# The first layer's row factor read from a PSUM bank that ACT fills, with y1 in one bank

## The diff under test

ScalarE copies each chunk's x_row into a new PSUM bank, row_ps, and the first layer's products read their row factor from it. The copy for the chunk after the next is placed at step 4 of a round, and it waits for the last product that read the bank. The bank comes from y1, which goes from two banks to one, so that TensorE waits for the relus of the chunk before at each chunk's first matmul; the direct relu moves from step 7 to step 6 of a round, and for chunk 0 ahead of the rounds. The load of x_row now waits for the copy and no longer for the product.

```diff
--- before
+++ after
@@ constants
-YBUF = 2
+Y2BUF = 2
-MOVE_SQUARES_AT, COPY_SWAPPED_AT, RELU_HIDDEN_AT, RELU_DIRECT_AT = 6, 3, 5, 7
+MOVE_SQUARES_AT, COPY_SWAPPED_AT, RELU_HIDDEN_AT, RELU_DIRECT_AT, COPY_ROW_AT = 6, 3, 5, 6, 4
-SQUARE_FIRST_AT, RELU_DIRECT_FIRST_AT = 1, 3
+SQUARE_FIRST_AT = 1
@@ banks
-        y1, y2 = ps("y1", [P, YBUF, C]), ps("y2", [P, YBUF, C])
+        y1, y2 = ps("y1", [P, C]), ps("y2", [P, Y2BUF, C])
+        row_ps = ps("row_ps", [P, C])
@@ sync
-                    sp.wait_ge(s_prod, step.n + 1)
+                    sp.wait_ge(s_row_ps, step.chunk + 1)
                     load_row(ahead)
@@ tensor
-                return (y1 if step.layer == 1 else y2)[:, step.chunk % YBUF, :]
+                return y1[:, :] if step.layer == 1 else y2[:, step.chunk % Y2BUF, :]
...
-                if step.first() and step.layer == 1 and step.chunk >= YBUF:
-
-                    pe.wait_ge(s_hidden_ps, 2 * (step.chunk - YBUF + 1))
-                    pe.wait_ge(s_hidden, step.chunk - YBUF + 1)
-                    pe.wait_ge(s_direct, 2 * (step.chunk - YBUF + 1))
+                if step.first() and step.layer == 1 and step.chunk:
+
+                    pe.wait_ge(s_hidden_ps, 2 * step.chunk)
+                    pe.wait_ge(s_hidden, step.chunk)
+                    pe.wait_ge(s_direct, 2 * step.chunk)
@@ scalar
+            def copy_row(chunk):
+
+                act.wait_ge(s_row[chunk % XBUF], loaded(chunk))
+                if chunk:
+                    act.wait_ge(s_prod, LAST_OF[1, chunk - 1].n + 1)
+                act.activation(row_ps[:, :], x_row[:, chunk % XBUF, :], ACT.Copy).then_inc(s_row_ps, 1)
...
+            copy_row(0)
             square_alone(0)
...
+            copy_row(1)
             round_w2(0)
             relu_hidden(0)
+            relu_direct(0)
             for step in STEPS[T1 // PAIR:]:
...
-                if step.round == 0 and step.at == RELU_DIRECT_FIRST_AT:
-                    relu_direct(0)
...
+                if step.at == COPY_ROW_AT and step.round < NCHUNK - 2:
+                    copy_row(step.round + 2)
@@ vector
                 if step.layer == 1:
-                    dve.wait_ge(s_row[b], loaded(step.chunk))
+                    dve.wait_ge(s_row_ps, step.chunk + 1)
...
                 if step.layer == 1:
-                    at = x_row[:, b, :]
+                    at = row_ps[:, :]
```

More of the change, by code:

```diff
@@ L221, in build @@
         s_rot = [[sem(f"s_rot{b}_{g}") for g in range(GROUPS)] for b in range(XBUF)]
+        s_row_ps = sem("s_row_ps")
         s_prod = sem("s_prod")
@@ L378, in sums_of @@
             def sums_of(step):
-                return (y1 if step.layer == 1 else y2)[:, step.chunk % YBUF, :]
+                return y1[:, :] if step.layer == 1 else y2[:, step.chunk % Y2BUF, :]
             def high_part(step):
                 y = sums_of(step)
-                if step.first() and step.layer == 1 and step.chunk >= YBUF:
-                    pe.wait_ge(s_hidden_ps, 2 * (step.chunk - YBUF + 1))
-                    pe.wait_ge(s_hidden, step.chunk - YBUF + 1)
-                    pe.wait_ge(s_direct, 2 * (step.chunk - YBUF + 1))
-                if step.first() and step.layer == 2 and step.chunk >= YBUF:
-                    pe.wait_ge(s_sum_top, BPC * (step.chunk - YBUF + 1))
+                if step.first() and step.layer == 1 and step.chunk:
+                    pe.wait_ge(s_hidden_ps, 2 * step.chunk)
+                    pe.wait_ge(s_hidden, step.chunk)
+                    pe.wait_ge(s_direct, 2 * step.chunk)
+                if step.first() and step.layer == 2 and step.chunk >= Y2BUF:
+                    pe.wait_ge(s_sum_top, BPC * (step.chunk - Y2BUF + 1))
                 if step.layer == 2 and step.chunk == 0:
@@ L441, in squares @@
                     pe.wait_ge(s_sq_parts[chunk % SQ_BUF], parts_moved(chunk))
-                pe.matmul(y1[:, chunk % YBUF, :], wq[:, :], sq_parts[:, chunk % SQ_BUF, :], start=False, stop=True,
+                pe.matmul(y1[:, :], wq[:, :], sq_parts[:, chunk % SQ_BUF, :], start=False, stop=True,
                           skip_group_check=True).then_inc(s_sqmm, 1)
@@ L447, in _ @@
             for _ in range(WARM):
-                pe.matmul(y2[:, YBUF - 1, :], zeros[:, 0:SIZE], zeros[:, :], start=True, stop=True)
+                pe.matmul(y2[:, Y2BUF - 1, :], zeros[:, 0:SIZE], zeros[:, :], start=True, stop=True)
             for step in STEPS:
@@ L482, in relu_hidden @@
             def relu_hidden(chunk):
-                y = y1[:, chunk % YBUF, :]
+                y = y1[:, :]
                 summed(1, chunk)
@@ L524, in relu_top @@
                     cols, n = slice(b * DIM, (b + 1) * DIM), chunk * BPC + b
-                    act.activation(top[:, cols], y2[:, chunk % YBUF, cols], ACT.Relu, bias=biases[:, 1:2],
+                    act.activation(top[:, cols], y2[:, chunk % Y2BUF, cols], ACT.Relu, bias=biases[:, 1:2],
                                    accum_out=sum_top[:, n:n + 1]).then_inc(s_sum_top, 1)
@@ L532, in relu_last_top @@
                 act.wait_ge(s_sum_top, BPC * chunk)
-                act.activation(top[:, :], y2[:, chunk % YBUF, :], ACT.Relu, bias=biases[:, 1:2])\
+                act.activation(top[:, :], y2[:, chunk % Y2BUF, :], ACT.Relu, bias=biases[:, 1:2])\
                    .then_inc(s_top, 1)
+            def copy_row(chunk):
[3 more added lines that the diff above has]
+                act.activation(row_ps[:, :], x_row[:, chunk % XBUF, :], ACT.Copy).then_inc(s_row_ps, 1)
             def square_alone(chunk):
```

## The program it belongs to

```python
# x: (1024, 32, 64) f32; w0: (128, 32*32); w1: (128, 64*32)
def _cin(x, weights, biases):
    B, F, D = x.shape
    hidden, finals = x, []
    for i, (w, b) in enumerate(zip(weights, biases)):
        size = w.shape[0]
        z = jnp.einsum('bhd,bfd->bhfd', hidden, x).reshape(B, hidden.shape[1] * F, D)
        y = jax.nn.relu(jnp.einsum('bcd,oc->bod', z, w) + b[None, :, None])
        if i != len(weights) - 1:
            hidden, direct = (y[:, :size // 2, :], y[:, size // 2:, :])
        else:
            direct = y
        finals.append(direct)
    return jnp.concatenate(finals, axis=1).sum(-1)
```

## The kernel as it stood

| | before |
|---|---|
| time, median of 3 runs | 297.92 us (297.13 to 299.07) |
| profiled execution, its own time | 295.03 us |
| its span (slowest of 8 cores; all 290.0 to 293.2) | 293.2 us |
| PE busy | 262.1 us, 89% |
| DVE busy | 260.2 us, 89% |
| POOL busy | 249.2 us, 85% |
| ACT busy | 225.5 us, 77% |

### One profiled run, no edit

The page is one execution under the profiler, slowest core; times in us unless marked ns, Lnnn a source line. Parts: engine busy times, 40 slices in busy tenths (PEclk is TensorE's granted clock), DMA queues, the critical chain, the costliest instruction groups (busy, mean ns, idle before and its releaser), DMA issues.

```text
span 293.2 us, 3324 instructions; the slowest of 8 cores (290.0 to 293.2 us)
## 1 busy us (share of the span) xinstructions
PE 262.1 (89%) x902; PEld 168.9 (58%) x902; DVE 260.2 (89%) x210; ACT 225.5 (77%) x480; POOL 249.2 (85%) x105
## 2 busy tenths in 40 slices
PE   6287956999999889989999899999999898999995
PEld 2134534677656566557566565766675565675672
DVE  0659678699999999999999999999999999999880
ACT  1458843969987797978689596997889696996980
POOL 0326865699999899989998879999998999999891
PEclk9689977899999999999999999999999999999999
DMA  6999999897859859287977949487876858200100
GB/s 148 252 241 177 271 257 246 204 224 162 207 153 191 183 112 247 64 227 169 182 192 153 229 99 225 106 194 181 178 198 141 210 121 211 72 10 3 41 0 10
DMA packets 18292, 47.57 MB, mean 162 GB/s; under 512 B 3200, under 2 KB 3424, under 8 KB 18272
## 3 DMA queue, kind: packets, MB, share of 16 engines
q1 hardware_dynamic: 18272, 47.35, 69.9%
HBM read 40.29 MB, written 0.10 MB: 138 GB/s over the span
## 4 chain that ended last, share of the span: by engine, by line
POOL 25%; issue 21%; DVE 19%; ACT 15%; DMA 10%; PE 6%; SPq 3%; ACTq 0%; DVEq 0%; POOLq 0%
POOL zl L278 24%; DVE z L679 9%; DVE z_ps L679 8%; ACT zh L473 7%; DMA sq_parts<-sq_high 5%; DMA raw_w<-w 4%; ACT direct L505 3%; ACT hidden_ps L492 2%; PE y L415 2%; PE y L426 2%; DMA swapped<-hidden 2%; PE y L405 2%; DVE zl L278 2%; POOL sq_low L610 1%; ACT hidden L496 1%
## 5 line engine op out<-in xcount | busy, mean ns | idle before, releaser
L278 POOL TENSOR_TENSOR zl<-z,zh 128x1024 fp32r<-128x1024 f32 x89 | 234.0, 2657 | 19.2 <-ACT zh L473 18.7
L473 ACT ACTIVATE zh<-z 128x1024 fp32r<-128x1024 f32 x89 | 94.0, 1063 | 21.9 <-DVE z L679 19.7
L415 PE MATMUL y<-zh,w2h 128*128 128x512 f32 x184 | 84.5, 459 | 3.9 <-ACT zh L473 3.0
L415 PE MATMUL y<-zh,w2l 128*128 128x512 f32 x184 | 72.7, 395 | 0.0
L679 DVE TENSOR_TENSOR z<-swapped_ps,x_rot 128x1024 f32<-128x1024 f32 x57 | 67.1, 1210 | 3.1 <-ACT swapped_ps L517 1.7
L405 PE MATMUL y<-z,raw_w 128*128 128x512 f32 x144 | 68.8, 601 | 0.0
L679 DVE TENSOR_TENSOR z<-hidden_ps,x_rot 128x1024 f32<-128x1024 f32 x53 | 62.4, 1210 | 0.0
L426 PE MATMUL y<-zl,w2h 128*128 128x512 f32 x184 | 56.0, 402 | 0.0
L415 PEld LDWEIGHTS y<-zh,w2h 128*128 128x128 f32 x184 | 34.8, 189 | 26.6 <-issue 12.6
L679 DVE TENSOR_TENSOR z<-x_row,x_rot 128x1024 f32<-128x1024 f32 x19 | 31.9, 1677 | 16.7 <-DMA x_rot<-x_rots 16.7
L473 ACT ACTIVATE zh<-z_ps 128x1024 fp32r<-128x1024 f32 x31 | 31.7, 1024 | 14.9 <-DVE z_ps L679 14.3
(11 more groups left out here) (36 smaller groups left out, 166.1 us busy)
## 6 DMA issues: line engine op xcount, KB each, us to landing
x_rot<-x_rots SPq DMA_DIRECT2D x64, 512.0 KB, 8.3
x_row<-x_rows SPq DMA_DIRECT2D x16, 256.0 KB, 8.6
swapped<-hidden SPq DMA_DIRECT2D x32, 64.0 KB, 2.1
swapped<-hidden SPq DMA_DIRECT2D x16, 128.0 KB, 2.4
sq_parts<-sq_high SPq DMA_DIRECT2D x28, 64.0 KB, 4.6
raw_w<-w SPq DMA_DIRECT2D x4, 256.0 KB, 12.5
sq_parts<-sq_low SPq DMA_DIRECT2D x14, 64.0 KB, 4.7
x_sq<-x_own SPq DMA_DIRECT2D x3, 256.0 KB, 5.4
```

The costliest lines, as they stand in the source:

```text
L278: eng.tensor_tensor(zl[:, slot(step), :], from_z, zh[:, slot(step), :].bitcast(F32), ALU.subtract).then_inc(s_low[step.kind], 1)
L415: mm = pe.matmul(y, w[:, step.k * PAIR + j, :], zh[:, slot(step), j * C:(j + 1) * C], start=step.first() and j == 0 and w is wh, stop=Fals ...
L473: act.activation(zh[:, slot(step), :], from_z, ACT.Copy).then_inc(s_high, 1)
```

## Timing with the edit

Run time went down by 6.2%.

| | before | after |
|---|---|---|
| time, median | 297.52 us (4 runs, 295.72 to 299.07) | 278.94 us (4 runs, 278.47 to 279.44) |
| ratio to before, 95% interval | | 0.9378 (0.9321 to 0.9434) |
| span of the profiled execution | 293.2 us | 276.7 us |
| PE / DVE / ACT / POOL busy, us | 262.1 / 260.2 / 225.5 / 249.2 | 252.5 / 226.6 / 231.3 / 225.1 |

What follows compares the result with a forecast made beforehand. DVE was taken to set the pace, with 33 us less to do, until PE takes over: 11 us of PE's idle time and a few more make 14 us, 298 - 14 = 284 us, range 276 to 292.

Steps and rivals of the forecast that it cites:

- Main cause: First-layer products with both factors in SBUF run while POOL subtracts, and the two engines hold each other up there.
- DVE's share: With x_row in a bank, all 32 first-layer products take about 1.21 us: 33 us less on DVE.
- POOL's share: POOL's 89 subtractions each take 0.3 us less than their 2,657 ns average, giving POOL some 26 us back.
- The 2.36 us of one subtraction: POOL's subtraction beside products that read PSUM, taken from three in a row that took 7.07 us.
- The copies' price: 16 added copies on ACT, 0.60 us each, about 10 us; most fits into ACT's 32 us idle of 200.
- The scenario of a slower kernel, with ACT at the head of the chain: In-order ACT, above 90% busy, leads; its 10 us of copies fall on the end: about 305 us (slower: 0.04).
- The single bank of y1: PE waits for the previous chunk's relus, but these end some five microseconds before its next first layer; nothing counted.
- PE takes over: PE, idle only 10 of 200 us, limits the gain; closing most of that gives 5%, 11 us.
- a few more: Part of PE's busy time is matmuls stretched while waiting, worth a few us beyond 11: 14 in all.

## Looking back

### Why the prediction was right, and one term too small

The prediction was 284 us (276 to 292), faster with a chance of 0.90; measured were 278.94 us, a ratio of 0.9378.

- **Main cause, foreseen and shown.** The first-layer products had both factors in SBUF, so that they and POOL's subtractions, which read SBUF too, waited for each other. With one factor in PSUM the 19 products into z fell from 1,677 to 1,218 ns and DVE's busy time from 260.2 to 226.6 us. With the products alone put back on the SBUF tile, and everything else of the change kept, the kernel took 301.03 us.
- **DVE's share.** Foreseen were 33 us off DVE; it was 33.6, of which 32.8 in the 32 products (71.8 to 39.0 us).
- **POOL's share.** Foreseen were 26 us; its 89 subtractions gave 23.3 (2,657 to 2,400 ns each) and its busy time fell by 24.1. The 2.36 us of one subtraction was read from three of which the third had a product on two SBUF tiles beside it; the subtraction had started first and was not held up, so the figure stands. With DVE full, this relief pays little: with each first-layer product computed twice, which filled DVE again to 260.6 us and left POOL at 225.7, the kernel took 295.87 us, a ratio of 1.0013. With the products put back on the SBUF tile it was 1.0171, at DVE 262.0 and POOL 246.3 us, so POOL's relief by itself is worth about 1.6%.
- **The copies' price.** "Most of that fits" into ACT's idle time: all of it did. 16 copies of 587 ns cost 9.4 us of ACT, and with only the first copied, so that the later chunks used chunk 0's row, the time stayed (278.59 us). With the products on the old tile, what is left of the change (copies, single bank, moved relu, waits) cost 1.7%; the share of the copies in that is not known. The scenario of a slower kernel, with ACT at the head of the chain, didn't come.
- **The single bank of y1.** Foreseen was no cost, since the relus end some five microseconds early. The timeline after, with the direct relus and the next chunk's first matmul:

```profile
147.19 0.97 ACT L507 ACTIVATE direct<-y,biases 64x256 f32<-64x256 f32 x2
...
154.27 0.39 PE L417 MATMUL y<-zh,w1h 128*128 128x512 f32 x1
154.50 0.39 PE L417 MATMUL y<-zh,w1l 128*128 128x512 f32 x1
```

The relus end at 148.16 us, and PE writes the bank again at 154.27 us, with 6.1 us to spare; over chunks 2 to 15 it is 5.8 to 7.0 us. Chunk 1 is the exception, which the prediction didn't foresee. There the direct relu ends at 22.23 us and PE, idle for 3.3 us by then, starts at 22.48, about 1.0 us after its product was ready (21.44).

- **PE takes over: right, and mis-sized.** The prediction closed most of PE's idle time for 11 us and added "a few more", 3 us, for matmuls stretched while waiting, 14 us in all. The failed step is the size of these terms. In the middle of the run, over the same number of matmuls, the idle time of PE fell from 10.4 to 2.5 us, 7.8 less and not 11. Its busy time fell from 189.63 to 181.46 us, 8.2 less and not 3. Together that is 16 us. Of the 8.2 us, the lengths of the matmul records, added up one by one, account for 2.9 (305.8 to 302.8 us), as foreseen. The group where that shows most, before and after:

```profile
L415 PE MATMUL y<-zh,w1h 128*128 128x512 f32 x56 | 25.4, 454 | 7.8 <-ACT zh L473 7.8
```

```profile
L417 PE MATMUL y<-zh,w1h 128*128 128x512 f32 x56 | 23.6, 421 | 0.0
```

The other 5.2 us is the term that was left out: waits that don't show as idle time at all. A matmul record is 0.39 us long, but the next one can start 0.23 us after it (154.27 and 154.50 above), so the first 0.16 us of every pause is counted as busy. With fewer pauses the records overlap more, 121.3 us in all where it was 116.0, and the busy time shrinks with the work unchanged. One term was 3 us too large and another, of 5 us, was missing; that these two partly cancel is luck. The Trainium skill says in "Trainium Kernel Development and Optimization", section "Performance Expectations", that matmul busy time is a bad measure of the distance to the roofline, since matmuls are pipelined, and names the weight loads' busy share as one of two good ones. The trace agrees: by PE's busy share only 5% were to be had, while the time fell by 8% in this stretch (200 to 184 us) and the weight loads' share rose from 63% to 70% (125.65 of 200 to 128.50 of 184).
- **How hard PE bounds now.** Taking 13 us of matmuls from it (the first layer's low weights) gave 4.0 us by the times and 2.8 by the ratios to the kernel before; leaving out all copies but the first as well gave 6.1 us (5.0) in all. PE is the limit, but the other engines stand a few microseconds behind it; which one is next stays open.

### What to carry to other kernels

When VectorE and GpSimd run side by side, sort VectorE's instructions by where their operands lie and compare the same shape: here 3,073 against 1,210 ns told of a wait that the trace counts as busy time. If one factor can be read from PSUM, a copy on an engine with idle time pays for it, provided that VectorE sets the pace. Price the gain by what the next engine can still give, and don't read a full TensorE row as full of work.

### What the runs showed of the hardware

- Halving GpSimd's instruction to shorten the wait made the kernel 4% slower. The wait per product into z_ps did fall, from 2.2 to 1.1 us at most, but two halves back to back take 2.49 us where one whole takes 2.36, and four of 32 products waited 4.8 to 7.2 us while GpSimd ran several halves in a row.
- A product on SBUF operands that met no subtraction took 1.23 us, as against 1.21 to 1.22 us for one that reads PSUM: the place of the operand costs next to nothing by itself.
- A matmul's record is 0.39 us long while the next can start after 0.23 us, so pauses of up to 0.16 us count as busy: over the same matmuls TensorE's busy time fell by 8.2 us, 5.2 of it in such overlap.
